# Order of one mixer step: the norm's root first, the transposes in two pairs, the logits behind the products, the next image reordered at the end on two engines

**Profile.** The page is one execution under the profiler, slowest core; times in us unless marked ns, Lnnn a source line. Parts: engine busy times, 40 slices in busy tenths (PEclk is TensorE's granted clock), DMA queues, the critical chain, the costliest instruction groups (busy, mean ns, idle before and its releaser), DMA issues.

```text
span 592.8 us, 7735 instructions
## 1 busy us (share of the span) xinstructions
PE 478.7 (81%) x3000; PEld 369.5 (62%) x3000; DVE 286.1 (48%) x760; ACT 236.0 (40%) x359; POOL 135.3 (23%) x160
## 2 busy tenths in 40 slices
PE   1749989989979989979989996869686476676671
PEld 1749979979969979969979985754222121122261
DVE  0346486775866775766676786533101000100063
ACT  3266484584584584584484574202100000000100
POOL 7033215213204213204215213000220220220200
PEclk9969999989989989989999997858877897777876
DMA  6952020020020020020000076324999999999438
GB/s 215 287 216 78 1 80 0 1 80 1 1 79 1 2 79 0 1 80 0 1 2 1 1 319 270 129 80 193 408 402 423 400 406 420 401 412 394 162 109 250
DMA packets 22381, 94.62 MB, mean 160 GB/s; under 512 B 4047, under 2 KB 7696, under 8 KB 17226
## 3 DMA queue, kind: packets, MB, share of 16 engines
q1 hardware_dynamic: 19346, 91.12, 40.0%
q10 hardware_dynamic: 1208, 2.66, 1.4%
q0 software_dynamic: 1792, 0.36, 0.3%
HBM read 88.46 MB, written 5.27 MB: 158 GB/s over the span
## 4 chain that ended last, share of the span: by engine, by line
PE 57%; DMA 20%; ACT 11%; DVE 5%; SPq 3%; issue 2%; POOL 0%; ACTq 0%; DVEq 0%
DMA STAGE<-in_ew 18%; PE PS L446 16%; PE PS L483 11%; PE PS L496 8%; ACT XD L715 4%; PE PS L650 3%; PE PS L673 3%; PE PS L523 2%; PE PS L522 2%; ACT CV L746 2%; PE PS L541 2%; PE PS L515 2%; SPq L262 2%; DVE H L1178 2%; DMA X<-in_xp 1%
## 5 line engine op out<-in xcount | busy, mean ns | idle before, releaser
L446 PE MATMUL PS<-Wt,XD 128*122 128x192 f32 x576 | 98.5, 332 | 12.7 <-ACT XD L715 12.7
L446 PEld LDWEIGHTS PS<-Wt,XD 128*122 128x122 f32 x576 | 94.5, 188 | 13.9 <-issue 12.6
L673 PE MATMUL PS<-STAGE,HG 128*32 128x384 f32 x384 | 63.7, 664 | 31.7 <-DMA STAGE<-in_ew 30.6
L926 DVE SCALAR_TENSOR_TENSOR CV<-PS,CHAN,CV 128x857 f32<-128x857 f32 (+2 forms) x72 | 79.8, 1108 | 18.6 <-ACT CV L746 16.9
L405 POOL TENSOR_TENSOR AG<-AG,CV 128x732 f32<-128x732 f32 x24 | 50.9, 2121 | 159.8 <-ACT CV L757 159.8
L673 PEld LDWEIGHTS PS<-STAGE,HG 128*32 128x32 f32 x384 | 17.6, 143 | 74.1 <-DMA STAGE<-in_ew 44.6
L496 PE MATMUL PS<-Wf,AG 128*122 128x192 f32 (+1 forms) x336 | 61.4, 338 | 2.7 <-POOL AG L407 2.7
L283 POOL DMA_DIRECT2D YB<-YS x56 | 30.0, 544 | 135.7 <-ACT YS L859 135.7
L650 PE MATMUL PS<-STAGE,XPD 128*32 128x384 f32 x384 | 49.6, 597 | 13.8 <-DMA STAGE<-in_ew 12.6
L496 PEld LDWEIGHTS PS<-Wf,AG 128*122 128x122 f32 (+1 forms) x336 | 56.8, 194 | 2.8 <-POOL AG L407 2.8
L1137 DVE TENSOR_TENSOR HB<-PS,b1T 128x64 f32<-128x64 f32 x48 | 7.1, 218 | 78.5 <-PE PS L660 78.5
(11 more groups left out here) (124 smaller groups left out, 780.4 us busy)
## 6 DMA issues: line engine op xcount, KB each, us to landing
STAGE<-in_ew SPq DMA_DIRECT2D x64, 1152.0 KB, 22.3
X<-in_xp SPq DMA_DIRECT2D x8, 1134.0 KB, 5.1
out<-H SPq DMA_DIRECT2D x4, 504.0 KB
out<-H ACTq DMA_DIRECT2D x4, 504.0 KB
YB<-YS POOLq DMA_DIRECT2D x56, 6.0 KB, 5.2
H<-in_txt SPq DMA_DIRECT2D x1, 672.0 KB
Wt<-in_wt SPq DMA_DIRECT2D x1, 576.0 KB, 4.0
PB<-in_pos SPq DMA_DIRECT2D x1, 544.5 KB
```

What stands on the lines that cost most here:

```text
L446: mm = nc.tensor.matmul(bank(E_BANK[q])[0:ROWS, k * D:(k + 1) * D], XD[:, c, j, a:a + ROWS], Wt[:, c, r, :], start=(c + r == 0), stop=(c + ...
L673: mm = nc.tensor.matmul(bank(Y_BANK + g % 2)[TILE * p:TILE * p + TILE, 0:2 * D], HG[:, j, 2 * B * p:2 * B * p + TILE], w, start=(j == 0), ...
L926: nc.vector.scalar_tensor_tensor(out=cv[:, d:SEQ], in0=wide(U_BANK[c])[:, 0:SEQ - d], scalar=CHAN[:, c, k:k + 1], in1=cv[:, d:SEQ], op0=AL ...
```

**Starting point.**

| what | value |
|---|---|
| median time | 594.27 us |
| the profiled execution | 594.86 us, span 592.8 us |
| busy share of the span | PE 81%, DVE 48%, ACT 40%, POOL 23% |
| the chain that ended last | PE 57%, DMA 20%, ACT 11%, DVE 5% |
| x_order, ACT line 715 | 24 pieces, 37.4 us busy, 1639 ns each |
| copy of 128x128, POOL line 413 | 32 pieces, 9.5 us busy, 299 ns each |

**Task.**

```python
tok = einsum('bnp,dp->bnd', patches, w) + b            # 16x16 patches, stride 8
h = concat([concat([cls, tok], 1) + pos, txt], 1)      # (8, 858, 192), f32
# mixer, on xn = layernorm(h)
a = silu(causal_conv4(xn @ W1 + b1) + conv_b)          # 192 -> 384
g = silu(xn @ W2 + b2)
h = h + (a * g) @ Wf + bf
# soft mixture of experts, on x2 = l2norm(layernorm(h))
logits = einsum('bmd,dn->bmn', x2, scale * l2norm(phi))   # 64 experts
d, c = softmax(logits, over m), softmax(logits, over n)
xs = einsum('bmd,bmn->bnd', x2, d)
ys = gelu(xs @ w1[n] + b1[n]) @ w2[n] + b2[n]             # 192 -> 768 -> 192 per expert
out = h + einsum('bnd,bmn->bmd', ys, c)
```

**Change tried.** On ScalarE `root2_` becomes the first operation of a step. The reordering of the image after next is put at the end of the step (`x_order(b + 2)`), with channel 0 on ScalarE and channels 1 and 2 on GpSimd; that of image 1 stands ahead of the loop. `keep_cls` goes from VectorE to ScalarE. On TensorE the four `turn2` groups are made in two pairs, one ahead of `mixer_in(b, 1, 1)` and one behind it, and `logits` goes behind `mixer_in(b, 2, 1)`, with the first `embed` ahead of `column_turn`. ScalarE's `keep_x2t` and VectorE's `column_max` and `row_shift` are placed to match.

```diff
--- before.py
+++ after.py
@@ -406,6 +406,14 @@
                     txt_ = AG[:, c, tile_cols(RUN)]
                     nc.gpsimd.tensor_tensor(txt_, txt_, CV[:, c, NIMG:SEQ], ALU.mult).then_inc(ag_ready, 1)
 
+                def x_order(b):
+
+                    pool.wait_ge(in_x, (b + 1) * 16)
+                    wait(pool, emb_done, b * 3)
+                    for c in range(1, CH):
+                        src = X[:, c * BLOCKS:c * BLOCKS + RUN * SPAN].rearrange("p (i j) -> p j i", j=RUN)
+                        nc.gpsimd.tensor_copy(XD[:, c, :, :], src).then_inc(xd_ready, 1)
+
                 def twice(b):
                     for q in range(4):
                         t = slice(2 * q, min(2 * q + 2, TILES))
@@ -414,11 +422,14 @@
 
                 pool.wait_ge(mask_ready, 4)
                 twice(0)
+                x_order(1)
                 pool.wait_ge(in_const, N_CONST)
                 for b in range(B):
                     add_bf(b)
                     for c in range(CT):
                         gate(b, c)
+                    if b + 2 < B:
+                        x_order(b + 2)
                     if b + 1 < B:
                         twice(b + 1)
 
@@ -439,8 +450,8 @@
                     for k in range(2):
                         t = 2 * q + k
                         for c in range(CH):
-                            if t == 0:
-                                pe.wait_ge(xd_ready, b * CH + c + 1)
+                            if t + c == 0:
+                                pe.wait_ge(xd_ready, (b + 1) * CH)
                             for r in range(2):
                                 a, j = divmod(r * GRID + t, RUN)
                                 mm = nc.tensor.matmul(bank(E_BANK[q])[0:ROWS, k * D:(k + 1) * D], XD[:, c, j, a:a + ROWS], Wt[:, c, r, :],
@@ -586,17 +597,21 @@
                     mixer_in(b, 0, 1)
                     mixer_in(b, 1, 0)
                     if before:
-                        for q in range(4):
-                            turn2(s, q)
+                        turn2(s, 0)
+                        turn2(s, 1)
                     mixer_in(b, 1, 1)
                     if before:
-                        logits(s)
+                        turn2(s, 2)
+                        turn2(s, 3)
                     mixer_in(b, 2, 0)
                     mixer_in(b, 2, 1)
                     if before:
+                        logits(s)
+                    if after:
+                        embed(b + 1, 0)
+                    if before:
                         column_turn(s)
                     if after:
-                        embed(b + 1, 0)
                         embed(b + 1, 1)
                     if before:
                         column_wide(s)
@@ -707,12 +722,17 @@
                     wait(act, table_loaded, next(tables))
                     nc.scalar.activation(unused[:, :], ident[:, 0:1], function).then_inc(table_loaded, 1)
 
-                def x_order(b):
+                def x_order(b, channels=range(1)):
                     act.wait_ge(in_x, (b + 1) * 16)
                     wait(act, emb_done, b * 3)
-                    for c in range(CH):
+                    for c in channels:
                         src = X[:, c * BLOCKS:c * BLOCKS + RUN * SPAN].rearrange("p (i j) -> p j i", j=RUN)
                         nc.scalar.activation(XD[:, c, :, :], src, ACT.Identity).then_inc(xd_ready, 1)
+
+                def keep_cls(b):
+
+                    act.wait_ge(emb_used, b * 3 + 1)
+                    nc.scalar.activation(H[0:1, b, 0, :], PB[0:1, 0, :], ACT.Identity).then_inc(cls_done, 1)
 
                 def root1_(b):
                     act.wait_ge(mean1, (b + 1) * TILES)
@@ -788,7 +808,7 @@
                         nc.scalar.activation(CTt[:, j, lo:hi], bank(C_BANK[k])[:, 0:hi - lo], ACT.Identity).then_inc(ct_kept, 1)
 
                 act.wait_ge(x_pad, 2)
-                x_order(0)
+                x_order(0, range(CH))
                 act.wait_ge(in_const, N_CONST)
                 act.wait_ge(id_ready, 2)
                 nc.scalar.activation(W0H[:, :], W0[:, :], ACT.Identity).then_inc(w0_high, 1)
@@ -805,27 +826,33 @@
                 for b in range(B):
                     before, after = b > 0, b + 1 < B
                     s = b - 1
-                    if after:
-                        x_order(b + 1)
+                    if before:
+                        root2_(s)
                     tap3(b, 0)
-                    if before:
-                        root2_(s)
                     load_table(ACT.Silu)
                     gate_silu(b, 0)
                     tap3(b, 1)
                     if before:
-                        for q in range(4):
-                            keep_x2t(s, q)
+                        keep_x2t(s, 0)
+                        keep_x2t(s, 1)
                     conv_silu(b, 0)
+                    if before:
+                        keep_x2t(s, 2)
+                        keep_x2t(s, 3)
                     gate_silu(b, 1)
+                    tap3(b, 2)
                     conv_silu(b, 1)
-                    tap3(b, 2)
                     gate_silu(b, 2)
                     conv_silu(b, 2)
                     if before:
                         combine_exp(s)
+                    if after:
+                        keep_cls(b + 1)
+                    if before:
                         dispatch_exp(s)
                     load_table(ACT.Sqrt)
+                    if b + 2 < B:
+                        x_order(b + 2)
                     if after:
                         root1_(b + 1)
                     if before and after:
@@ -1068,16 +1095,14 @@
                         norm2_(s)
                     conv(b, 0)
                     conv(b, 1)
+                    conv(b, 2)
                     if before:
                         column_max(s)
                         row_shift(s)
-                    conv(b, 2)
+                    if after:
+                        keep_embed(b + 1, 0)
                     if before:
                         column_top(s)
-                    if after:
-                        keep_embed(b + 1, 0)
-                        keep_cls(b + 1)
-                    if before:
                         column_shift(s)
                     if after:
                         dve.wait_ge(cls_done, b + 2)
```

More of the change, by code:

```diff
@@ L807, in _ @@
                     s = b - 1
-                    if after:
-                        x_order(b + 1)
-                    tap3(b, 0)
                     if before:
                         root2_(s)
+                    tap3(b, 0)
                     load_table(ACT.Silu)
```

**Estimate beforehand.** The prediction took TensorE's order to set the mixer step's period: 3.5 us of waits and slow stretch removed, some 0.5 us lost, net 3 us, seven times 21 us, giving 573 us, between 566 and 584.

**After the run.** The kernel now needs 4.2% less time.

The changed kernel takes 568.85 us (median of 4 runs, 567.98 to 571.37) against 593.99 us before (593.59 to 595.35): ratio 0.9576, 95% interval 0.9548 to 0.9603, 25.1 us faster. The profiled execution took 567.98 us, with a span of 565.9 us.

The account below looks back on a forecast made before the run.

Parts of the forecast that it names:

- The expert stage: After the mixer steps: its weight stream starts from slots the mixer frees, so the seven steps' saving should reach the end whole.
- seven like steps of 3 us: Mixer steps, except step 0, which has no second norm to carry: net 3 us saved in each, 21 us together.
- The long wait: TensorE's third transpose group waits about 1.9 us a step for ScalarE's copy of the first; expected to go.
- The slower clock: TensorE behind the third transpose group's wait: slower products and transposes, 1.3 to 1.6 us in most steps; most should go.
- The wait ahead of the first transposes: TensorE, ahead of the 1.9 us wait in a step: a small wait, expected to go too.
- a wait for the second gate: TensorE's last input product may wait some 0.5 us, as the second gate's activation stands behind two more ScalarE copies.
- The start: Ahead of the loop: one reordering ahead of the phi root may cost 1 us.
- GpSimd's copies: Reordering at the step's end on GpSimd: 762 columns about 1.7 us, twice 3.5 us, before its next copies are due.
- The rival in which they hold the step up: GpSimd's strided copies take about 5 us each, delay the first norm's transposes 6 us a step: 612 us; slower 0.05.

**Why the prediction was right, and which terms were off.**

The main cause: TensorE sets the length of a mixer step, and in nearly every step it stood waiting 1.9 us in its transposes for ScalarE and, behind most of these waits, ran at its lower clock; the change takes both away. In the trace five steps lost 12.4 us to waits before and 0.6 after, and 7.7 us of work to the clock (granted 0.96 of 222.12 us, then 1.00). That makes 19.5 of the 20.95 us by which these five steps became shorter. The expert stage behind them starts that much earlier and is as long as it was, as forecast.

- **The time, 573 us within 566 to 584.** It is 568.85, inside, and the forecast gain of 21 us was 25.1. The cause and its place were right. That the total came so near owes something to errors that cancel: the forecast took seven like steps of 3 us, while five steps gave 4.2 each, the two before them 1.8 together (one such wait, 1.92 us, with the clock at 1.00 behind it) and the last one with its tail 4.1; and the start cost more than forecast.

- **The last step.** There the 1.9 us wait was only 0.67 us before, as no image is left to reorder. The waits of TensorE there, 12.4 us before and 8.3 after, account for the 4.1 us, and the largest of those that went, 2.7 us for GpSimd's last gate product, was not in the forecast.

- **The long wait and its way out.** The prediction put the third transpose group's wait at 1.9 us and expected it to go with the early root and one product between two pairs of transposes. It went, from 1.93 us in each of the five steps to none. Neither part does it alone: with the transposes back in one group the kernel took 576.62 us, as the third group again waited 0.67 to 0.80 us; with the reordering back at the head of the step it took 583.73 us, as TensorE waited 1.12 to 1.46 us for the first gate. The prediction's sum did not price the place of the logits; with them put back among the products TensorE waited 0.73 to 1.14 us for the fourth copy, and even the fastest execution took 582.25 us. The three losses, 7.8, 14.9 and over 13 us, add up to more than the gain: each part put back brings a wait of its own, and none of the three can be left out. Not shown is what the split over two engines gives: no run put the whole reordering at the end of the step on ScalarE alone, or the copy of the class token back on VectorE.

- **The slower clock.** It was estimated at 1.3 to 1.6 us a step. Three useless products in the wait of the kernel before, so that TensorE is not idle there, made that kernel faster, 584.09 against 593.71 us. In the trace the five steps became 7.0 us shorter, 1.4 each, with the clock at 1.00 throughout. This shows that the idle time was what let the clock fall, and that the size was right as a mean; by the clock's rows single steps lost between nothing and 2.9 us. The Trainium skill says in "TensorE: Matmul & The Clock Gate", "Part 1: The HAM clock gate", that the clock goes by how busy the engine was lately and has two levels; by this the trace agrees, with the same product of 512 columns at 0.63 us (the level of 1.2 GHz) and at 0.39 us (2.4 GHz) some six microseconds apart.

- **Two terms of the step that were off.** The wait ahead of the first transposes was called a small one, from the rows of one step (0.17 us). In every other step it was 1.20 us, 2.8 us over five steps: ahead of every second step ScalarE also copies the combine weights (163.40 to 164.3 us), and the reordering behind it starts later. And 0.5 us was taken off for a wait for the second gate; it came to 0.19 us in every other step. Together these two, about 0.4 us a step each, are the better part of the difference between 3 us a step as forecast and 4.2 as measured (44.42 less 40.23).

- **The start.** One reordering ahead of the root of phi was to cost 1 us; the first input product started 3.4 us later. That was not ScalarE. About 1.4 us come from the first patch products, which now wait for all three channels: they start at 13.49 and not at 12.65 us and end at 27.92 and not at 26.52. The other 2.0 us are VectorE's, held up by GpSimd, as told below; moving GpSimd's copies behind its addition gained nothing (569.08 us) and did not end the hold-up. The 1.4 us flatter the change: ScalarE had the first image at 9.68 us in the trace before and at 7.63 in the one after. In the trace of the kernel before with useless products in the wait, whose start is the same code, it had the image at 7.61, the patch products ended at 24.57 and the first input product started at 39.28. Against that one trace the changed start costs 5.2 us, 3.4 of them by the patch products.

- **GpSimd's copies.** Estimated at 1.7 us from a smaller copy, they took 1.55 to 1.65 us, two in 3.15, and were done 1.1 us before the next work. The rival in which they hold the step up needed 5 us each; its 612 us is a little high even so, since 6 us in each of six steps on top of 573 makes 609.

Left open: with the logits put back among the products, two executions took 582 and 587 us and three 598 to 599 us. In the two traces, both of the longer ones, the granted clock was 0.65 to 0.66 over 8 us behind the logits; the shorter ones were not traced.

**What to carry to other kernels.**

When the engine that sets the time waits in the midst of its own work, price two things: the wait, and what its clock does behind it. Here a wait of 1.9 us a step cost on average about 1.4 us more behind it, and filling it with useless products, which saves only the second part, already made five steps 7.0 us shorter, of the 21 us that the change gave there. Then look for the chain that ends in that wait on the other engines, bring its head forward, and put work between the pieces that depend on each other; check each piece at more than one step, since this kernel's steps alternate.

**What was not expected of the hardware.**

**The clock does not go by the length of a wait alone.** In the kernel before, TensorE waited 1.92 to 1.93 us at one place in six steps; the rows are the wait and the 3.6 us behind it in the first, the second and the last of them (the granted clock is the number after the parenthesis):

```profile
83.96:85.88 1.92, 0.00 (x1) 1.00 0.67 284
85.88:89.48 3.60, 3.60 (x25) 1.00 0.02 5
126.34:128.26 1.92, 0.00 (x0) 1.00 0.68 288
128.26:131.86 3.60, 3.60 (x14) 0.60 0.02 5
...
306.10:308.03 1.93, 0.00 (x2) 1.00 0.00 0
308.03:311.63 3.60, 3.60 (x25) 1.00 0.02 5
```

The same wait was followed by a full clock in the first and in the last and by 0.60 in the second; the three between them had 0.60, 0.53 and 0.50. With the reordering put back at the head of the step, waits of 1.46 and 0.44 us in one step left the clock over five steps at 1.00. With the logits put back among the products, in an execution of 597.65 us, a wait of 1.13 us and 3.6 us that were mostly the logits' small products were followed by 0.66 over 8 us. What decides between these cases no run here shows.

**A tiny VectorE operation can wait out a long GpSimd one.** At the start of the changed kernel, GpSimd and VectorE:

```profile
38.36 3.04 POOL L399 TENSOR_TENSOR H<-H,BF 128x1344 f32<-128x1344 f32 x1
```
```profile
39.26 2.17 DVE L1067 TENSOR_TENSOR XS<-CHAN 128x3 f32<-128x3 f32 x1
```

The addition of three numbers per partition took 2.17 us and ended at 41.43, as GpSimd's addition ended at 41.40; before, with GpSimd through at 37.00, the same addition took 0.16 us. VectorE's evictions from PSUM beside GpSimd's work were not slowed (0.67 us in both kernels). The Trainium skill has this in "SBUF — State Buffer", "Who interferes with whom": a VectorE instruction with two inputs in SBUF contends with a GpSimd instruction that reads SBUF, and the ports that the two share are an exclusive lock. The trace agrees, with 2.17 us against 0.16. The same section of the Trainium skill names copies, too, among the operations that can contend for these ports. The trace before agrees: VectorE's copy of one row of 192 took 1.40 us beside GpSimd's gate product, and 0.25 us with GpSimd idle. The change moves this copy (`keep_cls`) to ScalarE, where it takes 0.36 us; what that alone is worth was not measured.
